# Delta rule: the two products that make a chunk's output, from 64x64 tiles to 128-row by 64-column tiles

## The chip, the cores and the metric

The kernel runs on one core of a Trainium2 chip. The metric is the device time of one execution in microseconds (us); of several runs the median counts. The engines are named as the profile names them: PE (TensorE's products) and PEld (its weight loads), DVE (VectorE), ACT (ScalarE), POOL (GpSimd) and SP (SyncE, which issues most transfers).

## The reference, cut to what matters

Two transformer layers run one after the other on an input of 4 x 512 x 128. The change touches the attention of the first layer, a gated delta rule with 8 heads, 8 modes per head and a 64x64 state for each mode:

```python
def step(S, inp):                                  # M=8 modes, H=8 heads, DK=DV=64, T=512 steps
    q_t, k_t, v_t, b_g, b_beta = inp
    S = S * jnp.exp(b_g)[..., None, None]
    kv = jnp.einsum('mbhk,mbhkv->mbhv', k_t, S)
    dv = (v_t[None] - kv) * b_beta[..., None]
    S = S + k_t[..., :, None] * dv[..., None, :]
    o_t = jnp.einsum('mbhk,mbhkv->mbhv', q_t, S)
    return (S, o_t)
...
o = jnp.einsum('tmbhv,hm->bthv', ys, softmax(mode_logits))   # weighted sum over the modes
o = o * sigmoid(x @ Wg)
return o.reshape(B, T, H * DV) @ Wo
```

Only the sum over the modes leaves the scan. After it come an MLP with four-bit quantization, a windowed attention and a mixture of experts; the change leaves them alone.

## The kernel before, in words

The scan is done in chunks of 64 steps. A group is one head of one batch element, 8 chunks long (c = 0 to 7); 32 groups make 256 chunks. The 8 modes stand as 4 units (i) on two halves of the 128 partitions: `lo` (0 to 63) holds one mode of a unit, `hi` (64 to 127) another. Nearly every product of a chunk is a set of 8 small products, 4 units by 2 halves, each 64x64, and in float32 the trace shows each of them as two weight loads and two matmuls; so a set is 16 loads and 16 matmuls. The half `lo` uses rows and columns 0 to 63 of TensorE, the half `hi` rows and columns 64 to 127.

The order is written out by hand in `iteration` of the PE program, chunk by chunk. For chunk n it runs: `back_ks` (state times key, not for c = 0), `turn_qt` (first product of the next chunk's inverse), `early_gram` (the chunk 15 ahead), `back_w` (w), `horner` 1, `turn_k` (the next chunk's keys turned, into `kt_p`), `back_q` (c > 0), `back_s` (state update, c < 7), `horner` 2, `back_o`, `decays` (for a later chunk), `horner` 3, and for c = 7 `back_y` (the output projection, in 128x128 tiles).

`back_q` (L963) multiplies the state `st` by the decayed queries `qg` and `back_o` (L969) the chunk's own `u` by the masked scores `ma`; both add into the bank `o_p`, mode `lo` into its lower half and mode `hi` into its upper half. At the end of a group DVE multiplies `o_p` by the gate, which stands on both halves, into `og`, and `back_y` contracts over all 128 partitions with `Wo` on both halves, which adds the halves up.

The other engines work chunk by chunk in fixed orders too. ACT: copy `kt` out of `kt_p` (L1050, waits for `turn_k`), then `u`, four instructions (L1058, waits for w), then the decays (L1068, L1071). DVE: `r`, `qt`, `ma`, `u2` (also named u in the trace, L1209), the sum after horner 1, the early part of a substitution (L1234, L1238), the new state (L1221), the sum after horner 2, the late part of the substitution (c = 2, 3 and 4 only), and the sum after horner 3 that is the inverse (L1213, tile `inv`), for which `turn_qt` of the next chunk waits. POOL rotates keys and queries and makes `qg`, 15 chunks ahead. `stood(sem, n)` is a wait as an instruction of its own; `pe.wait_ge` alone rides on the next instruction.

The PE program's loop body (`Fori` at L1039 and below) holds two groups, 16 chunks, and runs 16 times.

Of the kernel before, what the change touches and what calls it, by code (L numbers as in the profile page):

```python
# [23 lines left out]
U = M // 2  # L24
C = 64
# [109 lines left out]
def per_unit(ap):  # L135

    return ap.unsqueeze(1).broadcast_to([ap.shape[0], U, ap.shape[1]])


def stand(eng, sem, count, stood):  # L140

    eng.wait_ge(sem, count)
    eng.sem_inc(stood)
# [519 lines left out]
def delta_rule(s):  # L663
# [10 lines left out]
    with ExitStack() as ctx:  # L674
        def sb(name, shape, dt=F32):
            return s.sb(ctx, name, shape, dt)

        def sem(name):
            return s.sem(ctx, name)

        lo, hi = slice(0, C), slice(C, P)
        halves = (lo, hi)
# [18 lines left out]
        ma = sb("ma", [P, RING, U, 2, C])  # L701
        qg = sb("qg", [P, RING, U, C])
# [10 lines left out]
        st = [sb(f"state{i}", [P, U, DV]) for i in range(2)]  # L713
        sg = sb("sg", [P, U, DV])
        r, u, u2 = sb("r", [P, U, DV]), sb("u", [P, U, DV]), sb("u2", [P, U, DV])

        arg_p, gram_p, inv_p, kt_p, su_p, w_p, o_p, x_bank = s.bank
# [4 lines left out]
        def units(bank):  # L722
# [7 lines left out]
        rot2, rotd, gmd, argd, dkd, dqd, qgd = (sem(n) for n in (  # L730
            "rot_parts", "rotated", "decay_masked", "arg_mm", "decays", "q_decays", "q_decayed"))
# [4 lines left out]
        sgd, ksp, kgd, rd, wp, ud, u2d, op, sup, std = (sem(n) for n in (  # L736
            "state_decayed", "ks_mm", "ks_decayed", "r_done", "w_mm", "u_done", "u_decayed", "o_mm", "su_mm", "state_done"))
# [162 lines left out]
        def _(pe):  # L900
            mm = nc.tensor.matmul

            def stood(sem_, count):
                if not (isinstance(count, int) and count <= 0):
                    stand(pe, sem_, count, pe_stood)
# [8 lines left out]
            def back_ks(g, c, slot):  # L914
                stood(std, g * (CB - 1) + c)
                quads(su_p, kq[:, slot, :, :], st[c % 2]).then_inc(ksp, 1)

            def turn_qt(h, group, slot):
                if slot % CB in (0, CB // 2):
                    pe.wait_ge(d_in[slot % CB // (CB // 2)], group * D_IN + D_IN)  # L920
                stood(invd, h)
                quads(inv_p, ma[:, slot, :, 0, :], dd[:, slot % CB, :, 1, :]).then_inc(qtp, 1)

            def early_gram(e, slot):

                if not (isinstance(e, int) and e == 0):
                    pe.wait_ge(mad, e)
                stood(rotd, e + 1)
                q = RING + slot % 2
                for i in range(U):  # L930
                    for rows in halves:
                        last = mm(gram_p[rows, i * P:(i + 1) * P], kq[rows, slot, i, :], kq[rows, slot:q + 1:q - slot, i, :],  # L932
                                  start=True, stop=True)
                last.then_inc(gramd, 1)

            def back_w(n, g, c):

                pe.wait_ge(invd, n + 1)
                if c == 0:
                    stood(v_in[0], g * V_IN + V_IN)  # L940
                else:
                    stood(rd, g * (CB - 1) + c)
                rhs = vh[:, 0, :].unsqueeze(1).broadcast_to([P, U, DV]) if c == 0 else r
                quads(w_p, inv[c % 2], rhs).then_inc(wp, 1)

            def horner(wait, h, term, done):

                stood(wait, h + 1)
                quads(inv_p, qt, term).then_inc(done, 1)

            def turn_k(h, slot):

                stood(ktd, h)
                for i in range(U):
                    for rows in halves:
                        last = mm(kt_p[rows, i * C:(i + 1) * C], kq[rows, slot, i, :], s.c("eye2")[rows, :], start=True, stop=True)  # L956
                last.then_inc(ktp, 1)

            def back_q(n, c, slot):
                stood(qgd, n + 1)  # L960
                for i in range(U):
                    for rows in halves:
                        mm(o_p[rows, c * C:(c + 1) * C], st[c % 2][rows, i, :], qg[rows, slot, i, :], start=(i == 0), stop=False)  # L963

            def back_o(n, c, slot):
                stood(ud, n + 1)
                for i in range(U):
                    for rows in halves:
                        last = mm(o_p[rows, c * C:(c + 1) * C], u[rows, i, :], ma[rows, slot, i, 1, :],  # L969
                                  start=(c == 0 and i == 0), stop=(i == U - 1))  # L970
                last.then_inc(op, 1)

            def back_s(n, g, c):
                pe.wait_ge(ktd, n + 1)
                stood(u2d, g * (CB - 1) + c + 1)
                quads(su_p, kt[c % 2], u2).then_inc(sup, 1)

            def decays(e, group, c):

                for part in range(2):  # L980
                    if c == PART[part].start:
                        pe.wait_ge(qlog_in[part], group * QLOG_IN + QLOG_IN)
                if not (isinstance(e, int) and e == 0):
                    pe.wait_ge(dkd, e)
                    pe.wait_ge(dqd, e)
                stood(gmd, e + 1)
                for rows in halves:
                    mm(arg_p[rows, 0:U * C], identb[rows, :], hide[rows, :, :].rearrange("p u c -> p (u c)"), start=True, stop=False)
                for rows in halves:
                    mm(arg_p[rows, 0:U * C], s.c("later")[rows, :], gm[rows, :, :].rearrange("p u c -> p (u c)"), start=False, stop=True)  # L990
                for rows in halves:
                    last = mm(arg_p[rows, U * C:2 * U * C], pick[rows, :], qlog[rows, c, :, :].rearrange("p u t -> p (u t)"), start=True, stop=True)  # L992
                last.then_inc(argd, 1)

            def back_y(g):
                pe.wait_ge(ogd, g + 1)
                pe.wait_ge(wo_in, g * 32 + 32)
                pe.wait_ge(yd, g)
                for i in range(TB):
                    last = mm(y_p[:, i * P:(i + 1) * P], og[:, i * P:(i + 1) * P], wo[:, :], start=True, stop=True)  # L1000
                last.then_inc(yp, 1)

            def iteration(g, par, c, back, horners=True, grams=True):

                n = g * CB + c
                e, h = n + LAG, n + 1
                slot = par * CB + c
                hslot, eslot = (slot + 1) % RING, (slot + LAG) % RING
                hgroup = g + (c + 1) // CB
                if back and c > 0:  # L1010
                    back_ks(g, c, slot)
                if horners:
                    turn_qt(h, hgroup, hslot)
                if grams:
                    early_gram(e, eslot)
                if back:
                    back_w(n, g, c)
                if horners:
                    horner(qtd, h, dd[:, hslot % CB, :, 0, :], s1p)
                    turn_k(h, hslot)  # L1020
                if back:
                    if c > 0:
                        back_q(n, c, slot)
                    if c < CB - 1:
                        back_s(n, g, c)
                if horners:
                    horner(s1d, h, s1, s2p)
                if back:
                    back_o(n, c, slot)
                decays(e + 1, g + 2, c)  # L1030
                if horners:
                    horner(s2d, h, s2, s3p)
                if back and c == CB - 1:
                    back_y(g)

            pe.wait_ge(ready0, 2)
            for n in range(FIRST, 0):
                iteration(n // CB, n // CB % 2, n % CB, False, n == -1, n > FIRST)
            with pe.Fori(0, H * B // 2) as gg:  # L1039
                for par in range(2):  # L1040
                    for c in range(CB):
                        iteration(gg * 2 + par, par, c, True)
# [136 lines left out]
        def _(v):  # L1179
            V = nc.vector  # L1180
# [60 lines left out]
            LATE_SUB = {2: (1, 4), 3: (5, 8), 4: (9, 12)}  # L1241

            V.tensor_copy(identb[:, :], s.c("eye2"))
            V.tensor_copy(pick[:, :], s.c("pick"))
            V.tensor_scalar(hide[:, :, :], per_unit(s.c("upto")), 1.0, 30000.0, ALU.subtract, ALU.mult).then_inc(ready0, 1)
            v.wait_ge(ready0, 2)
# [988 lines left out]
```

## Time and profile before

| | |
|---|---|
| median of 3 runs | 3386.48 us (3373.28 to 3389.03) |
| the profiled execution | 3408.66 us |
| its span, from the first to the last instruction | 3406.8 us |
| PE busy | 2627.9 us (77%), 50267 matmuls |
| PEld busy | 2244.5 us (66%), 50267 loads |
| DVE busy | 1808.2 us (53%) |
| ACT busy | 1098.5 us (32%) |
| POOL busy | 1624.6 us (48%) |
| mean granted TensorE clock | 0.915 of full |

The delta rule takes from about 340 to about 2470 us of the span; its steady loop begins at about 480 us. Busy times are unions: while one matmul drains, the next streams, so an engine that is 84% busy is not at 84% of its peak. A matmul's record is longer than the distance to the next: in a set of 16 the records begin some 29 ns apart and each lasts some 219 ns.

### The profile page before, as it was taken

Reading aid. Unit: us, or ns where it says so; the run is one execution under the profiler, and the core shown is the slowest. Engines: PE = TensorE matmul, PEld = TensorE weight load, DVE = VectorE, ACT = ScalarE, POOL = GpSimd, SP = SyncE. Lnnn points to the kernel's source line nnn. Section 1 sums busy time; section 2 is a strip of 40 time slices with the busy share of each in tenths; the row PEclk is TensorE's granted clock in tenths of the full one; section 3 lists DMA queues with packets and bytes.
Section 4 is the critical chain, followed back from the end, with each engine's and each line's share of the span. In section 5 each row is a group of like instructions: output and inputs, shape, how many; then the busy total and the mean of one; then the engine's idle time right before and its main releaser. Section 6 shows DMA issues by size and latency. Waiting matters only on the chain. (4 is left out here: it accounts for less than half of the span.)

```text
span 3406.8 us, 130602 instructions
## 1 busy us (share of the span) xinstructions
PE 2627.9 (77%) x50267; PEld 2244.5 (66%) x50267; DVE 1808.2 (53%) x4523; ACT 1098.5 (32%) x3772; POOL 1624.6 (48%) x1718
## 2 busy tenths in 40 slices
PE   4824888888888888888888888888822279879997
PEld 3303778877877777787787787788711158855554
DVE  5632556555555655565565565556566646633333
ACT  2732333333333332333333333333312136522221
POOL 0208666666666666666666666666600025500000
PEclk7967999999999999999999999999956589979999
DMA  1373332332232233233333323231200000000000
GB/s 46 148 206 78 52 72 49 55 80 49 55 75 55 49 66 65 50 68 64 57 61 65 59 50 75 53 54 31 39 7 0 0 14 0 0 20 19 18 18 12
DMA packets 565676, 173.55 MB, mean 51 GB/s; under 512 B 479392, under 2 KB 540480, under 8 KB 564544
## 3 DMA queue, kind: packets, MB, share of 16 engines
q1 hardware_dynamic: 495360, 160.76, 21.7%
q10 hardware_dynamic: 69696, 4.33, 1.4%
q8 instruction: 412, 6.75, 0.9%
q14 instruction: 208, 1.70, 0.2%
HBM read 107.83 MB, written 57.15 MB: 48 GB/s over the span
## 5 line engine op out<-in xcount | busy, mean ns | idle before, releaser
L1132 POOL TENSOR_TENSOR t<-qk,tab 128x512 f32<-128x512 f32 x544 | 680.2, 1272 | 8.5 <-DMA qk<-qk_d 8.5
L1068 ACT ACTIVATE dk<-bank,lnb 128x64 f32<-128x64 f32 x1088 | 253.3, 315 | 540.4 <-PE bank L992 526.2
L1050 ACT ACTIVATE kt<-bank 128x256 f32<-128x256 f32 x257 | 98.9, 385 | 953.3 <-PE bank L956 793.2
L1141 POOL TENSOR_TENSOR kq<-t 128x512 f32<-128x512 f32 x272 | 344.6, 1267 | 90.2 <-POOL t L1132 45.3
L911 PE MATMUL bank<-s,qt 64*64 64x64 f32 x8224 | 360.9, 222 | 14.7 <-DVE s L1213 11.8
L911 PEld LDWEIGHTS bank<-s,qt 64*64 64x64 f32 x8224 | 330.4, 139 | 36.7 <-issue 21.4
L932 PE MATMUL bank<-kq 64*64 64x128 f32 x4336 | 314.3, 283 | 33.6 <-POOL kq L1141 20.6
L1204 DVE TENSOR_TENSOR ma<-bank,dk 128x512 f32<-128x512 f32 x271 | 187.3, 691 | 203.2 <-PE bank L932 170.7
L1146 POOL TENSOR_TENSOR gm<-const,logdec 128x256 f32<-128x256 f32 x272 | 167.0, 614 | 264.0 <-PE bank L992 261.8
L1153 POOL TENSOR_TENSOR qg<-kq,dq 128x256 f32<-128x256 f32 x271 | 197.5, 729 | 190.3 <-issue 189.6
L932 PEld LDWEIGHTS bank<-kq 64*64 64x64 f32 x4336 | 259.9, 142 | 41.0 <-issue 41.0
L911 PE MATMUL bank<-dd,ma 64*64 64x64 f32 x4112 | 188.5, 229 | 107.2 <-issue 60.7
L1213 DVE TENSOR_TENSOR inv<-bank,dd 128x256 f32<-128x256 f32 x257 | 108.3, 422 | 285.7 <-PE bank L911 285.7
L969 PE MATMUL bank<-ma,u 64*64 64x64 f32 x4096 | 191.5, 228 | 84.6 <-ACT u L1058 69.5
L911 PEld LDWEIGHTS bank<-dd,ma 64*64 64x64 f32 x4112 | 158.0, 139 | 137.1 <-issue 128.0
L1213 DVE TENSOR_TENSOR s<-bank,dd 128x256 f32<-128x256 f32 x514 | 216.3, 421 | 51.7 <-PE bank L911 48.8
L1058 ACT ACTIVATE u<-bank,modew 128x64 f32<-128x64 f32 x1024 | 236.8, 320 | 9.8 <-DVE u L1209 8.2
L911 PE MATMUL bank<-u,kt 64*64 64x64 f32 x3584 | 166.3, 221 | 94.2 <-issue 81.5
L969 PEld LDWEIGHTS bank<-ma,u 64*64 64x64 f32 x4096 | 159.6, 139 | 109.9 <-issue 96.6
L2188 DVE SCALAR_TENSOR_TENSOR moe_act_moe<-bank,moe_b1c,moe_sg_moe 128x512 f32<-128x512 f32 x128 | 95.5, 750 | 214.5 <-ACT moe_sg_moe L2052 214.5
L911 PEld LDWEIGHTS bank<-u,kt 64*64 64x64 f32 x3584 | 139.2, 136 | 103.5 <-issue 103.4
L1161 POOL TENSOR_TENSOR sg<-state,gam 128x256 f32<-128x256 f32 x192 | 117.9, 614 | 168.4 <-DVE state L1221 103.1
(348 smaller groups left out, 5804.7 us busy)
## 6 DMA issues: line engine op xcount, KB each, us to landing
d_img<-xblk SPq DMA_DIRECT2D x33, 512.0 KB, 2.6
tab<-tab_d SPq DMA_DIRECT2D x128, 128.0 KB, 3.1
qk<-qk_d SPq DMA_DIRECT2D x128, 128.0 KB, 2.8
qk<-qk_d SPq DMA_DIRECT2D x256, 64.0 KB, 2.4
dd<-d_img SPq DMA_DIRECT2D x396, 32.0 KB, 2.7
tab_d<-proj_tab SPq DMA_DIRECT2D x32, 384.0 KB, 6.4
m_img<-ma SPq DMA_DIRECT2D x264, 32.0 KB, 2.4
mblk<-m_img SPq DMA_DIRECT2D x33, 256.0 KB, 3.1
```

Source lines behind the costliest of these rows:

```text
L911: last = mm(out[rows, i * C:(i + 1) * C], lhsT[rows, i, :], rhs[rows, i, :], start=start, stop=stop)
L932: last = mm(gram_p[rows, i * P:(i + 1) * P], kq[rows, slot, i, :], kq[rows, slot:q + 1:q - slot, i, :], start=True, stop=True)
L969: last = mm(o_p[rows, c * C:(c + 1) * C], u[rows, i, :], ma[rows, slot, i, 1, :], start=(c == 0 and i == 0), stop=(i == U - 1))
L1058: last = A(u[:, i, :], w_p[:, i * C:(i + 1) * C], ACT.Copy, scale=s.modew[:, bass.ds(head, 1), i:i + 1].rearrange("p o u -> p (o u)"))
L1068: last = A(dk[:, i, :], arg_p[:, i * C:(i + 1) * C], ACT.Exp, bias=s.lnb[:, bass.ds(e, 1), i:i + 1].rearrange("p o u -> p (o u)"))
L1132: last = TTT(dst[:, :, :, :], qk[:, :, part, t].unsqueeze(2).broadcast_to([P, 2, U, C]), tab[:, part, :, t].unsqueeze(1).broadcast_to([P, ...
L1141: TTT(kq[:, slot:q + 1:q - slot, :, :], t1[:, :, :, :], t2[:, :, :, :], ALU.add).then_inc(rotd, 1)
L1146: TTT(gm[:, :, :], per_unit(s.c("upto")), scalars(s.logdec, e), ALU.mult).then_inc(gmd, 1)
L1153: TTT(qg[:, slot, :, :], kq[:, RING + slot % 2, :, :], dq[:, :, :], ALU.mult).then_inc(qgd, 1)
L1161: TTT(sg[:, :, :], st[c % 2][:, :, :], scalars(s.gam, n), ALU.mult).then_inc(sgd, 1)
L1204: TTT(ma[:, slot, :, :, :], gram_p[:, :].rearrange("p (u w c) -> p u w c", u=U, w=2), dk[:, :, :].unsqueeze(2).broadcast_to([P, U, 2, C]), ...
L1213: TTT(out[:, :, :], units(inv_p), dd[:, slot % CB, :, 0, :], ALU.add).then_inc(done, 1)
```

## The change

`back_q` goes, and its work is done in `back_o`, after the second horner. A product now contracts over all 128 partitions, both modes of a unit at once: the state part goes to the column tile `lo` of `o_p`, the chunk part to the column tile `hi`. For c = 0 there is no state part; the lower half of that column block of `o_p` is zeroed once, ahead of everything. PE waits for `qg` and `u` in front of the first load. The gate and the output projection stay as they are, since they add up the two halves whatever these hold.

```diff
-            def back_q(n, c, slot):
-                stood(qgd, n + 1)
+            def back_o(n, c, slot):
+
+                pe.wait_ge(qgd, n + 1)
+                pe.wait_ge(ud, n + 1)
                 for i in range(U):
-                    for rows in halves:
-                        mm(o_p[rows, c * C:(c + 1) * C], st[c % 2][rows, i, :], qg[rows, slot, i, :], start=(i == 0), stop=False)
-
-            def back_o(n, c, slot):
-                stood(ud, n + 1)
-                for i in range(U):
-                    for rows in halves:
-                        last = mm(o_p[rows, c * C:(c + 1) * C], u[rows, i, :], ma[rows, slot, i, 1, :],
-                                  start=(c == 0 and i == 0), stop=(i == U - 1))
+                    if c > 0:
+                        mm(o_p[lo, c * C:(c + 1) * C], st[c % 2][:, i, :], qg[:, slot, i, :], start=(i == 0), stop=(i == U - 1))
+                    last = mm(o_p[hi, c * C:(c + 1) * C], u[:, i, :], ma[:, slot, i, 1, :], start=(i == 0), stop=(i == U - 1))
                 last.then_inc(op, 1)
...
                 if back:
-                    if c > 0:
-                        back_q(n, c, slot)
                     if c < CB - 1:
                         back_s(n, g, c)
...
             V.tensor_copy(identb[:, :], s.c("eye2"))
+            V.memset(o_p[lo, 0:C], 0.0)
             V.tensor_copy(pick[:, :], s.c("pick"))
```

## Rows read from the trace of the kernel before

**Rows 1.** Busy time by window: length, then each engine's busy us (instructions), clock, DMA.
```profile
400.00:2440.00 2040.00, 1722.34 (x43890) 1614.78 (x43892) 1157.62 (x3092) 643.43 (x2550) 1353.15 (x1411) 0.96 0.31 59
```

**Rows 2.** Groups of PE, 400 to 2440 us: count | busy, mean ns | idle before, releasers.
```profile
L911 PE MATMUL bank<-dd,ma 64*64 64x64 f32 x3920 | 179.6, 229 | 98.5 <-issue 60.6 <-DVE inv L1213 21.3 <-DMA dd<-d_img 0.2
...
L911 PE MATMUL bank<-u,kt 64*64 64x64 f32 x3424 | 159.1, 221 | 92.5 <-issue 79.8 <-DVE u L1209 12.7
```

**Rows 3.** PE's waits, 400 to 2440 us: who waited for what, total us, times, longest.
```profile
PE bank L911 <- issue: 158.2, 157, 3.2
PE bank L969 <- ACT u L1058: 67.9, 77, 4.2
PE bank L911 <- DVE inv L1213: 21.3, 47, 0.6
...
PE bank L969 <- issue: 12.2, 27, 1.0
```

**Rows 4.** Timeline of one chunk, c = 2: start, length in us, instructions, count.
```profile
1240.41 0.22 PE L911 MATMUL bank<-state,kq 64*64 64x64 f32 x1
...
1244.04 0.66 PE L956 MATMUL bank<-const,kq 64*64 64x64 f32 x16
...
1244.50 0.66 PE L963 MATMUL bank<-qg,state 64*64 64x64 f32 x16
...
1244.73 0.38 ACT L1050 ACTIVATE kt<-bank 128x256 f32<-128x256 f32 x1 [3.15 <-PE bank L956]
...
1244.97 0.66 PE L911 MATMUL bank<-u,kt 64*64 64x64 f32 x16
1245.02 0.92 ACT L1058 ACTIVATE u<-bank,modew 128x64 f32<-128x64 f32 x4
...
1245.43 0.66 PE L911 MATMUL bank<-s,qt 64*64 64x64 f32 x16
...
1246.08 0.68 PE L969 MATMUL bank<-ma,u 64*64 64x64 f32 x16
...
1247.22 0.70 PE L911 MATMUL bank<-s,qt 64*64 64x64 f32 x16
...
1247.72 0.68 PE L911 MATMUL bank<-state,kq 64*64 64x64 f32 x16
...
...
1248.30 0.41 DVE L1213 TENSOR_TENSOR inv<-bank,dd 128x256 f32<-128x256 f32 x1
```

**Rows 5.** Timeline of PE where it stopped inside a set, in the next chunk.
```profile
1252.08 0.43 PE L911 MATMUL bank<-u,kt 64*64 64x64 f32 x8
1254.28 0.39 PE L911 MATMUL bank<-u,kt 64*64 64x64 f32 x7 [1.77 <-issue]
```

**Rows 6.** Windows between ends of such stops: columns as in Rows 1.
```profile
1221.95:1269.84 47.89, 40.71 (x1103) 38.55 (x1104) 29.77 (x84) 15.63 (x62) 34.37 (x37) 1.00 0.35 75
1232.04:1238.13 6.09, 4.46 (x123) 4.24 (x123) 2.97 (x7) 1.92 (x9) 4.54 (x5) 1.00 0.33 62
```

**Rows 7.** DMA queue of instructions, 400 to 2440 us: packets, MB, share of 16 engines.
```profile
q8 instruction: 382, 6.26, 1.3%
```

**Rows 8.** Timeline of PE at the head of the loop.
```profile
1283.69 0.68 PE L911 MATMUL bank<-dd,ma 64*64 64x64 f32 x16 [3.02 <-issue]
```

**Rows 9.** Timeline of PE where 128x128 tiles stand between 64x64 ones.
```profile
1216.02 0.63 PE L911 MATMUL bank<-s,qt 64*64 64x64 f32 x16
1216.58 1.16 PE L1000 MATMUL bank<-wo,og 128*128 128x128 f32 x8
1217.67 0.68 PE L911 MATMUL bank<-dd,ma 64*64 64x64 f32 x16
```

**Rows 10.** Timeline of PE in the setup, where two 128x64 column tiles alternate.
```profile
53.64 1.32 PE L300 MATMUL bank<-wbt,hT 128*64 128x128 f32 x20
```

**Rows 11.** Timeline of PE at c = 6 of a group.
```profile
1343.13 1.12 PE L969 MATMUL bank<-ma,u 64*64 64x64 f32 x16 [4.01 <-ACT u L1058]
```

**Rows 12.** The window that begins with it: columns as in Rows 1.
```profile
1343.10:1348.20 5.10, 4.97 (x87) 4.51 (x89) 1.61 (x4) 1.22 (x5) 1.72 (x3) 0.69 0.04 6
```

## The prediction, made before the changed kernel ran

> **What bounds the kernel now.** I read the page of busy times first: PE leads, and the delta rule fills most of the span. Then the busy times by window: in the steady stretch from 400 to 2440 us, 245 chunks long (3920 matmuls of one set of 16, [rows 2]), PE is busy 1722 of 2040 us, DVE 57% and POOL 66% of it [rows 1]. So a chunk takes 8.33 us on average. Then the timeline of one chunk where nothing went wrong: from state-times-key to the next one, 1240.41 to 1247.72, it takes 7.31 us [rows 4]. The question is what the other 1.0 us is, and what within the 7.31 us the removed work touches.
>
> Within the undisturbed chunk PE is not simply full. `turn_k` ends at 1244.04 + 0.66 = 1244.70; ACT then copies `kt` (ends 1245.11) and makes `u` (1245.02 + 0.92 = 1245.94), and `back_o` starts at 1246.08 [rows 4]. PE has `back_q`, `back_s` and horner 2 in between, at 0.47 us a set (1244.50 to 1244.97, and again to 1245.43), so it would be free for `back_o` at 1245.90 and waits 0.18 us for ACT. In 77 chunks the wait is long enough to be listed, 67.9 us in all [rows 3]. So the path is turn_k, ACT, `back_o`, decays, horner 3, DVE's inverse, the next `turn_qt`.
>
> Outside it there are stops of PE put down to "issue", nothing that the profile shows: 158.2 us at the helper line L911, 12.2 us at `back_o` [rows 3]. One lies in the middle of `back_s`: 8 matmuls, then 1.77 us of nothing, then the rest [rows 5]. A wait for data would stand ahead of a set. The spacing gives them away: between two such stops lie 123 loads and 123 matmuls, over 47.89 us there are 2207 of them, which is nine times 245 [rows 6], and the queue that carries instructions moved 382 packets of 16.4 KB while 87,782 loads and matmuls ran, one packet for 230 [rows 1, 7], a little under 245 as each head of the loop asks for some again. So PE reads its program in pages of some 245 loads and matmuls, and where the next has not come it stops. Pages came every 47.89 / 9 = 5.32 us in that stretch, the slowest after 6.09 us [rows 6]. The undisturbed chunk needs 87,782 / 245 = 358 loads and matmuls, 1.46 pages, so PE at its own pace would want one every 7.31 / 1.46 = 5.00 us: a little faster than they come.
>
> **The change part by part.**
>
> *Fewer instructions.* A chunk with c > 0 had 16 matmuls in `back_q` and 16 in `back_o`, and has 16 in both together; with c = 0 it had 16 and has 8. For the 16 chunks of a loop pass that is 14 x 32 + 2 x 16 = 480 loads and matmuls less, 30 a chunk: 328 instead of 358, 1.34 pages instead of 1.46. A chunk of 7.31 us (7.46 with the switch below) then takes a page only every 7.46 / 1.34 = 5.57 us, 0.57 us later than now; each stop shrinks by up to that. How much is there to shrink: 158.2 + 12.2 us, less 15 loop heads of 3.02 us, which a jump back costs whatever the body holds [rows 8], less the rest of the 60.6 us ahead of `turn_qt` (15.3 us, where the inverse is late, [rows 2]): 109.8 us. If all were short they would go entirely, 115 us over 256 chunks; if all were like the 1.77 us of [rows 5] there would be 62, and 62 x 0.57 = 35 us would go, 37 over 256 chunks. `back_s` alone holds 79.8 us of it [rows 2], which are the long ones. I take the middle: **minus 76 us**.
>
> *The time of `back_q`.* PE loses 224 sets of 0.47 us, 105 us. But in the undisturbed chunk they ran while ACT was making `u`: `back_s` and horner 2 move up by 0.47 us, and the wait ahead of `back_o` grows from 0.18 to 0.65 us. What is late next is ACT, exactly as now. Nothing is gained there: 0, and the 105 us only if `u` were never late.
>
> *What the earlier `back_s` and horner 2 give.* In [rows 4] horner 3 ends at 1247.92 but the inverse starts at 1248.30, with no idle time of DVE ahead of it: DVE is still at the late substitution, which stands behind the sum after horner 2. That sum moves up with horner 2. Waits of `turn_qt` for the inverse are listed 47 times, 21.3 us, 0.45 us each [rows 3]; the usual rest of some 0.18 us stays. 47 x 0.27 = **minus 13 us**, ends 0 and 22.
>
> *The merged set.* Two column tiles must stream side by side, as the two diagonal tiles do now. Setup has such pairs, 128x64: 20 matmuls of 128 columns in 1.32 us, 0.066 each [rows 10], against 8 in 1.16 us, 0.145 each, for one 128x128 tile of the same width [rows 9]. So pairs do run at once, and a set of 16 should take 0.47 us as `back_o` does now. With c = 0 the 8 matmuls on one column tile take the time of 8 pairs: the same. Cost 0.
>
> *The switch of shape.* A 128-row tile now stands between 64-row ones in every chunk. The trace has that at the output projection [rows 9]. Usually a set starts 0.20 us before the one ahead of it has ended (1247.92 against 1247.72, [rows 4]); after the 128x128 set only 0.07 us before (1217.74 against 1217.67), and its own 16 take 0.02 us longer than usual. So leaving costs 0.15 us, on the path from `back_o` to horner 3. Entering costs as much by the same rows (1216.65 against 1216.58), but ahead of `back_o` PE will have stood 0.65 us waiting for `u`, with nothing in flight. 256 x 0.15 = **plus 38 us**; ends 0 and, with both sides, 77.
>
> The Trainium skill has a rule that speaks against the change here: TensorEngine Tiling (Array Packing), section Tiling Modes, says that going from one tiling mode to another drains TensorE. The trace agrees, with the 0.15 us above. Taken strictly it is paid twice a chunk, 77 instead of 38 us.
>
> *The waits.* `qg` is made 15 chunks ahead and is never late; the wait for `u` was there before, with the same decays, horner 3 and next state-times-key behind it. The memset is one instruction before the loop, under 0.41 us by the nearest row, DVE's 128x256 [rows 4]: 0. Transfers, POOL and the copies on ACT keep their number and order.
>
> Sum: -76 - 13 + 38 = -51 us. On the profiled execution, 3408.7 us (span 3406.8 and 1.9 around it), that is 3358 us; that execution lies 22 us above the median, which I put down to the scatter of runs. From the median, 3386.5 - 51: **3336 us**.
>
> **The rivals.**
>
> *A, pages set the pace throughout.* If every chunk is as long as its pages take, 0.122 pages less at 5.32 us each is 0.65 us a chunk, 167 us, and the switch hides behind them: 3220 us. For it: over nine pages the stops keep to the page grid [rows 6]. Against: 67.9 us of waits for `u` and 21.3 us for the inverse [rows 3] are waits of a PE that had its page.
>
> *B, the stops stay as long in sum.* If a page's arrival is set by other traffic rather than by when it was asked for, PE merely reaches the stop sooner: +38 - 13 = +25, 3411 us, slower. Against: stops recur on a grid of instructions, not of time [rows 6]. The Trainium skill, Runtime: NRT & Kernel Launch, section Instruction fetch mechanics, has the 256-instruction blocks and calls crossing one mostly hidden; by that there would be nothing to win, and the stop of 1.77 us [rows 5] disagrees.
>
> *C, slower: the column tiles do not pair.* In [rows 10] both tiles stream the same operand (`wbt`); here the two stream different ones, `qg` and `ma`. If they took turns, the set would take 0.94 instead of 0.47 us, on the path: 224 x 0.47 = 105, and 105 + 38 - 76 - 13 = +54, 3440 us. It decides as soon as a set takes over about 0.7 us.
>
> *D, the clock.* After the 4.01 us wait for `u` at c = 6 the set took 1.12 instead of 0.68 us [rows 11], at a mean granted clock of 0.69 over 5.10 us [rows 12], so 3.2 us at 1.2 instead of 2.4 GHz, some 1.6 us lost. Waits that are 0.47 us longer could add one such spell a group: 32 x 1.6 = 51 us, which eats the gain: 3387 us.
>
> **How the numbers follow.** Forecast 0.50, A 0.20, B 0.15, C 0.10, D 0.05. The forecast's own range is 3296 to 3370 us (page gain 100 with one-sided switch; page gain 45, switch on both sides half the time, no gain at the inverse). The range 3265 to 3415 us reaches toward A and over B, and leaves out most of A and C, about 0.2. Faster or slower means by over 0.5%, 17 us, about what a measurement here can tell from none. Faster: nine tenths of the forecast, all of A, a little of D: 0.67. Within: the forecast's rest, most of D, a part of B: 0.14. Slower: 0.19.
>
> **What the profile after would show.** Fewer pages: the instruction queue's packets fall by about 7680 / 245 = 31. The "issue" waits at `back_s` fall below half of 79.8 us in the same stretch of chunks; if they stay, B. `back_o` has 16 matmuls of 128x64 with pairs starting together, in about 0.7 us from first start to last end; if 1.1 us, C. Waits of `back_o` for `u` grow in number and sum, to over 150 us; if they stay small, PE is still behind its pages (A). Horner 3 starts 1.14 us after `back_o` now (1246.08 to 1247.22, [rows 4]), and then some 1.29 us. An undisturbed chunk of under 7.2 us at c = 2 to 4 shows the inverse's gain. The prediction is wrong if the page stops are not shortened, or if something that stands in no row, such as a slower load for 128-row tiles of 64 columns, lengthens the merged set.

## The result, and the profile after

The changed kernel takes 3356.5 us (median of 8 runs, 3349.6 to 3366.9) against 3383.5 us of the kernel before on the same chip (8 runs, 3373.3 to 3394.5): a ratio of 0.9916, with a 95% interval of 0.9898 to 0.9934, or 27 us less. The forecast was 3336 us. The profiled execution of after took 3350.61 us, so it lies 6 us under its median, where that of before lies 25 us above its own.

From the page of after: the head, the busy times, and the queue that carries instructions.

```profile
span 3348.8 us, 122699 instructions
...
PE 2560.5 (76%) x46427; PEld 2131.5 (64%) x46427; DVE 1821.2 (54%) x4524; ACT 1098.8 (33%) x3772; POOL 1622.5 (48%) x1718
...
q8 instruction: 380, 6.23, 0.8%
```

PE runs 3840 matmuls and as many loads less (50267 before), 7680 together as counted, and q8 moves 380 packets where the whole execution of before moved 412: 32 less, 31 were forecast.

The steady stretch by window, columns as in [rows 1]. It holds 246 chunks (3936 matmuls `bank<-dd,ma` below, 16 a chunk).

```profile
400.00:2390.00 1990.00, 1661.56 (x40392) 1510.99 (x40392) 1175.02 (x3108) 645.50 (x2558) 1356.37 (x1416) 0.97 0.31 60
```

A chunk takes 8.09 us on average, 8.33 before. The clock stands at 0.97 (0.96 in [rows 1]).

What PE waited for in that stretch: total us, times, longest, as in [rows 3].

```profile
PE bank L965 <- ACT u L1052: 125.0, 196, 3.2
PE bank L911 <- issue: 115.1, 111, 3.0
PE bank L911 <- DVE inv L1207: 24.2, 120, 0.9
PE bank L911 <- DVE u L1203: 18.9, 14, 2.2
PE bank L956 <- issue: 13.1, 15, 1.7
...
PE bank L965 <- issue: 1.6, 3, 0.5
PE bank L966 <- issue: 1.4, 2, 0.8
```

"Issue" at the helper line L911 falls from 158.2 us to 115.1 us. With L956 (`turn_k`), L965, L966 and 1.0 us at L932, all PE waits put down to issue are 132.2 us. The kernel before has, beside the two of [rows 3], two smaller ones in its stretch:

```profile
PE bank L988 <- issue: 4.3, 10, 0.7
PE bank L956 <- issue: 4.1, 9, 0.7
```

Its four add up to 178.8 us, so 47 us are gone, while `turn_k` went up from 4.1 to 13.1 us. The wait for ACT's `u` grows from 67.9 us in 77 chunks to 125.0 in 196.

The same by groups of PE, columns as in [rows 2].

```profile
L911 PE MATMUL bank<-s,qt 64*64 64x64 f32 x7888 | 334.1, 223 | 25.5 <-issue 16.5 <-DVE s L1207 4.9
...
L911 PE MATMUL bank<-dd,ma 64*64 64x64 f32 x3936 | 172.3, 225 | 102.9 <-issue 72.7 <-DVE inv L1207 24.2
...
L911 PE MATMUL bank<-u,kt 64*64 64x64 f32 x3440 | 152.0, 224 | 29.6 <-DVE u L1203 18.9 <-issue 10.7
L911 PE MATMUL bank<-r,inv 64*64 64x64 f32 x3440 | 149.6, 219 | 13.8 <-issue 13.2
```

`back_s` (`u,kt`) had 79.8 us of stops [rows 2] and has 10.7. Ahead of `turn_qt` (`dd,ma`) they rose, from 60.6 to 72.7 us. The stops did not only shrink, they moved to other sets.

An undisturbed chunk of after, c = 3, `turn_qt` to `turn_qt`. (The chunk of [rows 4] has c = 3 too, not 2: counted from the output projection of [rows 9], its `turn_qt` is the fourth.) The timeline's columns are those of [rows 4], and a bracket gives the idle time ahead and what ended it.

```profile
2376.40 0.68 PE L911 MATMUL bank<-dd,ma 64*64 64x64 f32 x16
...
2378.69 0.66 PE L956 MATMUL bank<-const,kq 64*64 64x64 f32 x16
...
2379.23 0.68 PE L911 MATMUL bank<-u,kt 64*64 64x64 f32 x16
...
2379.67 0.92 ACT L1052 ACTIVATE u<-bank,modew 128x64 f32<-128x64 f32 x4
2379.71 0.66 PE L911 MATMUL bank<-s,qt 64*64 64x64 f32 x16
...
2380.74 0.24 PE L965 MATMUL bank<-qg,state 128*64 128x64 f32 x1 [0.36 <-ACT u L1052]
2380.74 0.27 PE L966 MATMUL bank<-ma,u 128*64 128x64 f32 x1
...
2381.16 0.22 PE L965 MATMUL bank<-qg,state 128*64 128x64 f32 x1
2381.20 0.22 PE L966 MATMUL bank<-ma,u 128*64 128x64 f32 x1
...
2382.03 0.63 PE L911 MATMUL bank<-s,qt 64*64 64x64 f32 x16
2382.49 0.63 PE L911 MATMUL bank<-state,kq 64*64 64x64 f32 x16
2382.70 0.42 DVE L1207 TENSOR_TENSOR inv<-bank,dd 128x256 f32<-128x256 f32 x1
2383.27 0.41 PE L911 MATMUL bank<-dd,ma 64*64 64x64 f32 x7 [0.15 <-DVE inv L1207]
```

Four things are to be read. The two column tiles stream together: the first pair starts at the same time, and the 16 matmuls take 0.68 us from 2380.74 to 2381.42. `turn_k` to `back_o` takes 2.05 us, as in [rows 4] (1244.04 to 1246.08, 2.04). `back_o` to horner 3 takes 1.29 us where it took 1.14. And the inverse starts at 2382.70, 0.04 us after horner 3 has ended (2382.66); in [rows 4] it started 0.38 us after (1248.30 against 1247.92). The whole chunk takes 6.87 us.

To see whether this holds in every chunk, I took from the trace the start of the first matmul of four sets (for `back_o` that of `ma,u`) in each of 239 chunks (all from the second pass of the loop on) and the time from each to the next. Medians over the chunks, in us; "e1" is the second profiled execution of before, at its median time.

```
                       before   e1      after
turn_qt to turn_k      2.295    2.295   2.313
turn_k to back_o       2.122    2.123   2.057
back_o to horner 3     1.136    1.136   1.283
horner 3 to turn_qt    1.516    1.365   1.250
mean chunk             8.291    8.204   8.072
tenth percentile chunk 7.019    7.012   6.879
```

The tenth percentile fell by 0.13 to 0.14 us, but it mixes chunks of different work: with the borders of the pages moved (below), the kernel before has 6.78 and 6.75 with the same loop. The shortest chunk at each place c of the group is a better measure of the undisturbed one. Over the four traces of before and the three of after that this document uses, in us:

```
c           1      2      3      4      5
before      6.74   6.76   7.11   7.01   6.74
after       6.88   6.83   6.88   6.87   6.89
```

At c = 3 and 4, where the late substitution held up the inverse, the chunk became shorter; at c = 1 and 5 it became 0.14 and 0.15 us longer. The five add up to 34.36 us before and 34.35 after, and at c = 0 and 7 the shortest chunk became 0.1 us longer. So what the mean chunk gained lies in the stops and waits above the undisturbed chunk.

### The profile page after: what moved, and what is told of

Read it like the earlier page. It is cut to its first block and busy times, and to the rows that moved or that the text cites. A ratio compares the mean times of both kernels' runs of the same rounds, so it can differ in the third digit from the quotient of the medians.

```text
span 3348.8 us, 122699 instructions
## 1 busy us (share of the span) xinstructions
PE 2560.5 (76%) x46427; PEld 2131.5 (64%) x46427; DVE 1821.2 (54%) x4524; ACT 1098.8 (33%) x3772; POOL 1622.5 (48%) x1718
## 5 line engine op out<-in xcount | busy, mean ns | idle before, releaser
L911 PE MATMUL bank<-s,qt 64*64 64x64 f32 x8224 | 348.4, 223 | 27.0 <-issue 17.9
L911 PEld LDWEIGHTS bank<-s,qt 64*64 64x64 f32 x8224 | 315.9, 139 | 64.4 <-issue 40.9
L932 PE MATMUL bank<-kq 64*64 64x128 f32 x4336 | 309.7, 280 | 33.2 <-POOL kq L1135 16.8
L932 PEld LDWEIGHTS bank<-kq 64*64 64x64 f32 x4336 | 253.5, 139 | 42.5 <-issue 42.5
L911 PE MATMUL bank<-dd,ma 64*64 64x64 f32 x4112 | 180.3, 225 | 110.8 <-issue 73.8
L965 PE MATMUL bank<-qg,state 128*64 128x64 f32 x1792 | 151.3, 229 | 129.4 <-ACT u L1052 127.8
L911 PEld LDWEIGHTS bank<-dd,ma 64*64 64x64 f32 x4112 | 152.3, 137 | 138.8 <-issue 130.7
L965 PEld LDWEIGHTS bank<-qg,state 128*64 128x64 f32 x1792 | 124.9, 140 | 153.2 <-issue 151.7
L911 PE MATMUL bank<-dd,qt 64*64 64x64 f32 x4112 | 178.8, 222 | 12.7 <-DVE qt L1192 10.4
L956 PE MATMUL bank<-const,kq 64*64 64x64 f32 x4112 | 176.6, 221 | 13.1 <-issue 13.1
L966 PE MATMUL bank<-ma,u 128*64 128x64 f32 x2048 | 181.8, 234 | 5.4 <-ACT u L1052 3.8
```

What stands on the lines that cost most here:

```text
L911: last = mm(out[rows, i * C:(i + 1) * C], lhsT[rows, i, :], rhs[rows, i, :], start=start, stop=stop)
L965: mm(o_p[lo, c * C:(c + 1) * C], st[c % 2][:, i, :], qg[:, slot, i, :], start=(i == 0), stop=(i == U - 1))
L966: last = mm(o_p[hi, c * C:(c + 1) * C], u[:, i, :], ma[:, slot, i, 1, :], start=(i == 0), stop=(i == U - 1))
```

## The experiments

Each kernel ran beside the kernel before on the same chip. What is "less" or "more" below compares medians.

**The kernel before once more.** No edit.

> The kernel before, once more, for a second profile. The profiled execution that the prediction's rows came from took 3408.7 us, 25 us above the median of eight unprofiled ones (3383.5). If its page stops were longer than usual, this profile has fewer us of 'issue' idle time at back_s (79.8 us there in 245 chunks, of which some 20 to 30 should go) at an unchanged count of instructions. If the scatter comes from elsewhere (heads of the loop, the other stages), the 'issue' time at back_s stays within 5 us of 79.8.

Measured: 3386.18 us, with 83.5 us of "issue" at `back_s` from 400 to 2440 us, within 5 us of the 79.8. So the 3408.66 us of the execution on which the prediction's rows rest did not come from longer stops at `back_s`; they were scatter, as assumed, and the sum was rightly set against the median.

**The removed instructions put back.** The changed kernel, with a set of the old 64x64 shape between horner 2 and `back_o`, where PE waits for `u`. What it writes is overwritten by `back_o`. It adds 28 loads and matmuls a chunk (14 of 16 chunks times 32).

```
+            def filler(c, slot):
+                for i in range(U):
+                    for rows in halves:
+                        mm(o_p[rows, c * C:(c + 1) * C], st[c % 2][rows, i, :], qg[rows, slot, i, :], start=(i == 0), stop=(i == U - 1))
...
+                    if c > 0:
+                        filler(c, slot)
```

> The changed kernel, with 8 products of 64x64 (16 loads, 16 matmuls) put in for c > 0 between horner 2 and back_o, where PE waits for u anyway; back_o overwrites what they write, so the output stays. The number of instructions is that of the kernel before; the order of back_s and horner 2, the tiles and the switch are those of the changed one. Page theory (fewer instructions, later page crossings are the gain): the gain goes and the switch stays, 3356 + 60 to 75, about 3420 us. Rival (the gain comes from back_s and horner 2 moving up, or from less TensorE work; the number of instructions counts for nothing): 3356 us, up to 3370, as the filler's 0.47 us lie in the wait for u.

Measured: 3333.88 us (5 runs, 3329.3 to 3338.5), ratio 0.9854 [0.9818, 0.989]. That is 23 us less than after, with nearly as many instructions as before. The page of this kernel:

```profile
PE 2651.4 (80%) x50011; PEld 2231.2 (67%) x50011; DVE 1813.0 (54%) x4524; ACT 1096.3 (33%) x3772; POOL 1619.1 (49%) x1718
...
q8 instruction: 411, 6.73, 0.9%
```

It fetches 411 packets and is faster than after with 380. In the 239 chunks its waits put down to issue are 128.5 us, those of after 131.6. By itself this speaks against the count of instructions as the cause. Before believing it I asked whether something else had changed with it: where in the chunk the borders of the pages fall.

**The state part left out.** The kernel before without `back_q`, all in 64x64 tiles. It has 28 loads and matmuls a chunk less, two fewer than the change takes away, and no switch of shape.

```
                     for rows in halves:
                         last = mm(o_p[rows, c * C:(c + 1) * C], u[rows, i, :], ma[rows, slot, i, 1, :],
-                                  start=(c == 0 and i == 0), stop=(i == U - 1))
+                                  start=(i == 0), stop=(i == U - 1))
...
-                    if c > 0:
-                        back_q(n, c, slot)
```

> The kernel before without back_q: the state part of the output is left out (that part of the computation is missing, so this is a time only). Everything stays on 64x64 tiles, with 448 instead of 480 loads and matmuls less per 16 chunks, and back_s and horner 2 move up as in the change. Against the changed kernel it differs by the switch of tile shape alone. Theory of the prediction (leaving the 128-row tiles costs 0.15 us a chunk on the path): 3356 - 38, about 3318 us. Rival (the switch hides, behind pages or waits): 3350 to 3360 us, as the changed kernel.

Measured: 3372.59 us (12 runs, 3360.5 to 3384.7), ratio 0.9962 [0.9939, 0.9985]: 16 us more than after, though it does less. Its timeline in a chunk with c = 2:

```profile
636.46 0.68 PE L969 MATMUL bank<-ma,u 64*64 64x64 f32 x16 [0.26 <-ACT u L1056]
...
637.60 0.66 PE L911 MATMUL bank<-s,qt 64*64 64x64 f32 x16
```

`back_o` to horner 3 takes 1.14 us, as before the change; the median over 239 chunks is 1.136. So the 0.147 us more in after come with the 128-row set and not with the missing set. The tenth percentile of the chunk is 6.745 us, 0.13 below after's, yet the run is slower. The groups of PE between 400 and 2440 us show where it stops instead:

```profile
L932 PE MATMUL bank<-kq 64*64 64x128 f32 x3968 | 285.7, 277 | 37.5 <-issue 37.5
...
L911 PE MATMUL bank<-state,kq 64*64 64x64 f32 x3472 | 153.5, 224 | 20.0 <-issue 20.0
```

These two sets had no stops worth listing in after (1.0 us at L932, none at `state,kq`).

**The order alone.** The kernel before, with `back_q` moved behind horner 2, directly ahead of `back_o`. Instructions and shapes are those of before; `back_s` and horner 2 come as early as in after.

```
-                    if c > 0:
-                        back_q(n, c, slot)
                     if c < CB - 1:
                         back_s(n, g, c)
...
+                    if c > 0:
+                        back_q(n, c, slot)
```

> The kernel before with back_q moved to directly in front of back_o, both on 64x64 tiles: the change's place without its tiles. back_q waits for nothing new, so PE runs it while ACT still makes u, up to the 0.65 us that back_o waits there. Instructions as before. Prediction's view (back_q is covered by ACT in its old place and in the new one alike; the late substitution gains): 3383 - 13, about 3370 us, at least not slower than 3385. Rival (moving up back_s and horner 2 is what the change won): about 3356 us. If it gets slower than 3395, the place behind horner 2 is on the path.

Measured: 3434.68 us (6 runs, 3419.4 to 3439.6), ratio 1.014 [1.0104, 1.0175]: 51 us more than before. Its shortest chunk at c = 3 and 4 is 6.74 us, where before has 7.11 and 7.01. The loss is in the stops. Waits of PE, whole execution:

```profile
PE bank L911 <- issue: 208.1, 185, 3.4
...
PE bank L969 <- ACT u L1058: 43.9, 32, 3.8
```

Before had 160.8 us in 162 over the whole execution. One reading, which no run tests, is that a stop ahead of `back_o`, while PE would wait for `u` anyway, costs nothing, and one behind it costs all of itself. Against the kernel with the state part left out, which has the same shortest chunk at c = 3 (6.74) and 28 loads and matmuls less, this one takes 62 us more. That pair bears the page step out nearly in full (76 us for 30). The filler contradicts it: it runs the same sets in the same order, 2848 matmuls in a pass of the loop against 2864 here, with `back_o` on 128-row tiles, and takes 101 us less. 90 us of that are waits put down to issue (128.5 against 218.0 in the 239 chunks).

**The borders of the pages moved, and nothing else.** 64 or 128 loads and matmuls once, ahead of the first chunk, in before and in after; a page is 245 loads and matmuls by [rows 6], so the borders in the loop fall a quarter or a half of a page elsewhere. The 128:

```
+            for i in range(128 // 8):
+                for rows in halves:
+                    mm(o_p[rows, C:2 * C], s.c("eye2")[rows, :], s.c("eye2")[rows, :], start=True, stop=True)
```

> The kernel before, with 64 loads and matmuls (16 products of 64x64 into a part of o_p that is written over later) put once ahead of the first chunk: the loop's body is the same to the instruction, only the page borders of PE's program fall 64 instructions earlier in it. One microsecond of work once. Theory 1 (where the borders fall within a chunk decides how long PE stops, and runs 2 and 3 differ from the change by that): the time moves by more than 10 us from 3384, either way. Theory 2 (number of instructions per time alone): 3380 to 3390 us.

> The changed kernel with the same 64 loads and matmuls ahead of the first chunk. Theory 1: more than 10 us away from 3356, either way; the mean of the three changed kernels with borders at 0, 64 and 128 against that of the three before gives the change without its luck. Theory 2: 3352 to 3362 us.

> The kernel before with 128 of them: borders half a page away. Theory 1: away from 3384 by more than 10 us, either way. Theory 2: 3380 to 3390 us.

> The changed kernel with 128 of them. Theory 1: away from 3356 by more than 10 us, either way. Theory 2: 3352 to 3362 us.

Measured, medians in us with the ratio to the unchanged kernel before, which took 3385.6 in the rounds of the shifted ones (the first line is the result from above):

```
shift   before                            after                             after less before
0       3383.5                            3356.5  0.9916 [0.9898, 0.9934]   -27
64      3370.9  0.9952 [0.9933, 0.9971]   3346.2  0.9865 [0.9832, 0.9897]   -25
128     3400.7  1.0041 [1.0024, 1.0059]   3331.3  0.9814 [0.9779, 0.9849]   -69
mean    3385.0                            3344.7                            -40
```

64 instructions that run once move the kernel before by 13 us, and the spread over three positions, 30 us, is larger than the change as delivered. The position of before was an average one, that of after the worst of three. Averaged over the three, the change is worth 40 us; differences from 25 to 69 us leave that mean uncertain.

The trace shows the borders move. Counted in matmuls from the head of the loop, before stops at 665, 1033 and 1643 in 10 to 13 of 15 passes; with the shift of 64, which is 32 matmuls, it stops at 634, 1002 and 1613, and with that of 128 at 604 and 1582. All waits put down to issue, in the 239 chunks: before 174.8 us (178.8 in e1), 165.8 and 192.1; after 131.6, 121.2 and 137.1. At each position the change lowers them, by 43 to 55 us.

Where the stops went: before with the shift of 128, groups of PE from 400 to 2440 us, against [rows 2]. This profiled execution took 3385.8 us, the shortest of its 12, so it shows the places and not the 17 us.

```profile
L911 PE MATMUL bank<-s,qt 64*64 64x64 f32 x7936 | 360.5, 221 | 59.7 <-issue 56.2 <-DVE s L1216 2.9
...
L911 PE MATMUL bank<-dd,ma 64*64 64x64 f32 x3968 | 177.7, 227 | 83.1 <-issue 42.0 <-DVE inv L1216 19.8
```

The stops ahead of `turn_qt` fell from 60.6 to 42.0 us, and those within horner 2 and 3 (`s,qt`) are 56.2 us.

A second thing differs between these executions. Once a group, at c = 6, ACT waits for a write of 512 KB to memory (`d_img`) to land. The row of the page for it (queue, count, KB each, median us from issue to landing), for before and for after:

```profile
d_img<-xblk SPq DMA_DIRECT2D x33, 512.0 KB, 2.6
```

```profile
d_img<-xblk SPq DMA_DIRECT2D x33, 512.0 KB, 3.4
```

With the shift of 128 after has 2.6 us, before with the shift of 64 has:

```profile
d_img<-xblk SPq DMA_DIRECT2D x33, 512.0 KB, 4.0
```

The median hides that the two groups of a loop pass differ: in before the write takes 4.6 us in one and 2.6 in the other. The means are 3.5 us in before and in after, 2.7 in after with the shift of 128, 3.9 in before with the shift of 64. ACT's `u` at c = 6 stands behind that transfer, and PE behind `u` [rows 11]. It does not decide alone: before with the shift of 128 has a mean of 2.7 us too and is the slowest of the three.

**The filler and the missing state part at the second position.** Both edits from above, on top of the shift of 128.

> Run 2 (the changed kernel with 16 loads and 16 matmuls more a chunk, in the wait for u) with the page borders half a page away. Theory 1 (run 2's 3334 was a lucky place of the borders; fewer instructions do help): slower than the changed kernel at the same shift (3331) by 15 us or more, and the mean of the two fillers lies above the mean of the changed ones (3345). Theory 2 (the number of instructions counts for nothing as long as they stand in the wait for u): again about 3335, the mean of the fillers at or under 3345.

> Run 3 (the kernel before without back_q, 64x64 tiles throughout, the state part of the output left out) with the borders half a page away. If run 3's 3373 was an unlucky place, this one lies at or under the changed kernel at the same shift: 3331 less the switch, 3295 to 3335. If leaving out back_q without joining the products is really worth less than the change, it is 3355 to 3385 again, and something in the joined set itself (not the switch, which it pays) saves time.

Measured: the filler 3368.42 us (12 runs, 3353.9 to 3384.5), ratio 0.9957 [0.9937, 0.9977]; without the state part 3332.71 us (5 runs, 3326.0 to 3336.5), ratio 0.9841 [0.9818, 0.9864]. Beside after at the same position, 3331.3, the filler costs 37 us, where at the first position it gained 23; the kernel without the state part differs by 1 us, where it took 16 more. So the 3333.9 us of the first filler were a lucky position and no proof against the count; but a mean of 7 us for 28 loads and matmuls a chunk isn't proof for it either. The traces speak against it: the filler's waits put down to issue are 115.9 us here, where after has 137.1. What it lost between the two positions it lost mainly at c = 6, where its mean chunk takes 8.13 us at the first and 9.97 at the second (after 9.06 and 9.00) and PE's waits for `u` add up to 12.3 and 69.9 us. And its `back_o` comes 0.03 us later than after's in the median, some 8 us over 256 chunks, which is as much as the mean of 7. Nor does the switch of shape show in these times: the kernel without it is slower by 9 us in the mean.

**ACT's two jobs swapped.** The changed kernel, with `back_u` ahead of `k_turned` in ACT's loop, so that `u`, for which `back_o` waits, comes before the copy of `kt` for the next chunk.

```
+                if back:
+                    back_u(n, head, g, c)
                 if back or c == CB - 1 and n == -1:
                     k_turned(n + 1, (c + 1) % 2)
-                if back:
-                    back_u(n, head, g, c)
```

> The changed kernel with ACT making u before it copies kt, which is not needed before the next chunk. In the changed kernel PE waits for u ahead of back_o, 125 us listed in 246 chunks and 0.5 us in nearly every one; u would now start after DVE's u2, about 0.75 us earlier. If ACT's order is what ends an undisturbed chunk: 11 of 16 chunks shorten by up to 0.5 us, 3356 - 60 to 90, about 3280 us, less if pages bound it then. If page stops fill the room at once: 3330 to 3356 us.

Measured: 3323.43 us (5 runs, 3321.5 to 3336.6), ratio 0.9835 [0.9809, 0.986], 33 us less than after. A chunk with c = 4:

```profile
959.96 0.66 PE L956 MATMUL bank<-const,kq 64*64 64x64 f32 x16
...
960.51 0.94 ACT L1052 ACTIVATE u<-bank,modew 128x64 f32<-128x64 f32 x4 [2.79 <-DVE u L1203]
960.98 0.66 PE L911 MATMUL bank<-s,qt 64*64 64x64 f32 x16
961.32 0.40 ACT L1044 ACTIVATE kt<-bank 128x256 f32<-128x256 f32 x1
961.59 0.26 PE L965 MATMUL bank<-qg,state 128*64 128x64 f32 x1
...
964.30 0.41 PE L911 MATMUL bank<-dd,ma 64*64 64x64 f32 x7 [0.33 <-DVE inv L1207]
```

`turn_k` to `back_o` now takes 1.63 us (959.96 to 961.59) where it took 2.05, and no wait for `u` is listed in it. `back_o` still starts 0.14 us after `u` has ended (961.45), as in [rows 4] (1246.08 against 1245.94), and 0.05 us before horner 2 has (961.64). In 115 of the 239 chunks `u` ends over 0.2 us ahead of `back_o`. There `back_o` starts 0.07 us before the end of horner 2, where in the kernel before, with `u` early, it starts 0.22 us before: entering the 128-row tile costs 0.15 us too, once no wait covers it. A part of the 0.42 us goes to the inverse, which is late again by 0.33 us; the tenth percentile of the chunk falls from 6.88 to 6.64. Over 256 chunks that would be 62 us; 33 came. The waits of PE, whole execution:

```profile
PE bank L911 <- issue: 136.9, 127, 3.1
...
PE bank L965 <- ACT u L1052: 50.5, 35, 3.5
...
PE bank L911 <- DVE inv L1207: 32.8, 104, 1.1
PE bank L956 <- issue: 32.2, 28, 2.0
```

The wait for `u` falls from 127.8 us in 203 (whole execution of after) to 50.5 in 35, and the waits put down to issue rise again, 136.9 at L911 against 117.8, and 32.2 at `turn_k` against 13.1 in the steady stretch. That a faster chunk reaches its page sooner would explain it; no run separates this from a move of the stops.

**The same at the second position.** With the shift of 128 on top.

> Run 11 (the changed kernel, ACT makes u first) with the page borders half a page away. The changed kernel won 25 us by that shift (3356 to 3331). If ACT's order and the place of the borders add up: 3323 - 25, about 3300 us. If the place of the borders is a lottery that a changed rhythm draws anew: anywhere from 3300 to 3345 us. Either way it says whether u first is worth more than the borders: its mean with run 11 against the 3344 of the changed kernel at the same two shifts.

Measured: 3305.17 us (6 runs, 3295.6 to 3311.6) against 3397.76 of before beside it (11 runs), ratio 0.9736 [0.9708, 0.9764]. This is the fastest kernel here: 26 us under after at this position (measured on another chip; the ratios to before are 0.9736 and 0.9814), and it fetches 377 packets, as many as after within 3. The gain of the swap is there at both positions.

## Why the prediction came out as it did

The time lies in the range and the sign is right; the sum said 51 us less, and 27 came at this position, 40 on average of three. Some of that is luck: the largest term rests on a reason that the runs do not bear out, and the place of the borders alone moves either kernel by 25 to 30 us. Step by step:

*Fewer instructions, -76.* This is the term that was mis-sized, and its reason is not borne out. The count was right (32 packets less for 31), and the stops of `back_s`, its main evidence, did fall, from 79.8 to 10.7 us. But all the waits put down to issue fell by only 47 us in the stretch, because stops came up at other sets; with the 45 and 55 us of the other two positions that is 48 to 59 us over 256 chunks. What the other terms as measured (+38 and -17, below) leave for the step agrees at this position: 27 + 38 - 17 = 48 us; on average of three, with 12 for the inverse, it is 40 + 38 - 12 = 66, against 52 in the listed stops. That the count of instructions lowers the stops is not shown: the two fillers put 28 a chunk back and have 128.5 and 115.9 us, after 131.6 and 137.1. What lowers them stays open. The step gave each chunk the same share of a page. By the trace the gain lies in c = 1 to 4: the mean chunk there fell from 7.867 (e1) to 7.597 us, and by 0.16 and 0.36 at the other two positions. With 32 groups of 4 such chunks the mean of 0.26 is 33 us. The other half (c = 0, 5, 6, 7, with the heads of the loop and the late `d_img`) fell by 8 us in the mean. And the step took the middle between "all stops short" and "all stops long" without asking where the new borders would fall; this alone moves the time by 30 us in before and by 25 in after. It belonged in the range as a term of its own.

*The time of `back_q`, 0.* Right. `turn_k` to `back_o` takes 2.05 us in the undisturbed chunk of both, and PE waits for `u` instead. The swap of ACT's jobs, which shortens it to 1.63, shows that ACT was the reason.

*The earlier `back_s` and horner 2, -13.* Right as a mean of the positions. The listed sum of waits for the inverse did not fall (21.3 to 24.2 us), which looks like a miss; but 47 waits of 0.45 us became 120 of 0.20, and 0.2 is the rest that the step had left standing. Counting from horner 3 to `turn_qt`, in the chunks c = 1 to 6 that take under 1.7 us there, the time above 1.27 us adds up to 21.2 us in before and 3.8 in after: 17 us. At the other two positions it is 12 and 6 us.

*The merged set, 0.* Right: pairs start together and 16 matmuls take 0.68 us. Rival C fell by that.

*The switch of shape, +38.* Right in size: `back_o` to horner 3 takes 1.283 us instead of 1.136 in the median, and within 0.03 us of 1.283 in some 200 of 239 chunks, 0.147 us where 0.15 was priced. The shortest chunks at c = 1 and 5 are longer by as much. The kernel without the state part, in 64x64 tiles, stays at 1.136. The Trainium skill, TensorEngine Tiling (Array Packing), section Tiling Modes, has such a drain on each change of mode; the trace agrees, with 0.147 us on leaving and 0.15 us on entering. In after the wait for `u` covers the entering, as the step had it. How much of the 38 us reaches the end is open: a part of the chunks would have stopped for a page in any case, and the mean of that stretch rose by 0.026 us (1.367 in e1 to 1.393), or by 0.06 as a mean of the three positions.

*The rivals.* A (3220, pages set the pace throughout) did not come: 125 us of waits for `u` in 196 chunks are waits of a PE that has its page. In part it is there: the swap lost about half of its gain to new stops, and the moved `back_q`, with a chunk 0.27 us and more shorter at c = 3 and 4, lost everything and 51 us more. B (3411, the stops stay as long in sum) did not come: they fell by 47 us here and by 45 and 55 at the other positions, though many moved to other sets. D (clock) did not come: 0.97 instead of 0.96. The forecast's own range does not follow from the terms that stand beside it: 100 with a one-sided switch gives 3386.5 - 100 - 13 + 38 = 3311 us and not 3296, and 45 with the switch on both sides half the time (+57) gives 3399 and not 3370.

*What the profile was to show.* Packets -32 for -31. `back_s` below half of 79.8: 10.7. Pairs in about 0.7 us: 0.68. Horner 3 after 1.29 us: 1.29. The undisturbed chunk under 7.2 at c = 2 to 4: 6.83 to 6.88; but at c = 2 before has 6.76, so this sign shows the inverse's gain at c = 3 and 4 alone. Waits for `u` over 150 us: 125.0, and 3.3 at L966, a miss; each is 0.64 us as worked out, but only 196 of 246 chunks have one, and the others came late to `back_o` or at its time.

**What stays open.** What sets the moment at which PE asks for its next page, and so how long a stop at a given place lasts, was not found. That the stops sit on a fixed grid of PE's instructions and that moving the grid moves the time is shown. That the count of instructions pays by itself is not: 28 a chunk are worth between -23 and +62 us, by the pair of kernels chosen, and the fillers' stops did not grow with them. Why the stops fell at all three positions stays open with it. The Trainium skill, Runtime: NRT & Kernel Launch, section Instruction fetch mechanics, has the engine fetch the next page while it runs the current one, with the crossing mostly hidden; the 132 us of stops in 1990, some 37 of them at the heads of the loop, show that here a good part is not.

## What to carry to other kernels

Split the time of a repeated unit into its undisturbed length and what lies above it, set by set, and price an edit in both: here the shortest chunk rose by 0.14 us at c = 1 where the switch stood alone and fell by 0.23 at c = 3 where the late inverse went, as the two terms have it; over c = 1 to 5 this came to nothing, and the gain lay in the rest. Compare repeats of the same work: a percentile over mixed chunks moved by 0.27 us with the borders alone. Before believing a gain of a per cent in a long unrolled loop, run it again with some 64 and 128 instructions put in once ahead of the loop; if that moves the time as much, compare means over positions. An engine that waits after an edit where it worked before (PE for `u`) names the next edit: swapping two jobs of ACT gave about as much again as the change.

## What the runs showed that was not expected

- 64 matmuls and loads that run once shift a kernel of 3.4 ms by 10 to 13 us, 128 by 17 to 40 us, the latter in either direction.
- A write of 512 KB takes 2.6 us to land in one execution and 4.0 in another, in the median of 33, and in one execution 2.6 and 4.6 by turns.
- Doing less can be slower: without the state part the kernel took 16 us more than after, and the same kernel with the borders moved by half a page 40 us less than that.
- The stop at the head of the loop (41.5 us in 15 passes in before, 37.3 in after) stays between 37 and 53 us in every kernel here.
- Entering and leaving a 128-row tile cost 0.15 us each, and the entering one costs nothing where PE waits for data anyway.
